# A graph attention kernel: full-height window picks, a loop body of two units, and reworked first and last stages

### What does this kernel compute?

```python
h = relu(layernorm(x))                       # (12500, 128)
q = h @ Wq.T + bq;  v = h @ Wv.T + bv        # nodes
k = edge_attr @ Wk.T + bk                    # (212500, 128)
qs, qd = q[src], q[dst]
in_m, out_m, diag_m = sum(qs*k), sum(qd*k), sum(qs*qd)     # per head
score = (segsoftmax(in_m/4, dst) + segsoftmax(out_m/4, dst)
         + segsoftmax(diag_m/4, dst)) * edge_weight ** lam
agg = segment_sum(score * v[dst], dst)
out = x + leaky_relu(agg @ Wo.T + bo, 0.1)
```

### What does the change do?

Picks: each window is loaded as 128 rows on 128 partitions (512 bytes each) in place of 64 partitions with two rows each (1,024 bytes), and a group's pick is four matmuls over 128 rows in place of eight over 64. The near rows of a unit come in one load in place of two. Two banks hold the keys in PSUM, in place of one, and one bank the picks, in place of two. Loop: the body holds two units, and the index, near, edge-feature and pa buffers are two deep in place of four; the rings of eight groups stay. Node stage: nine constants are loaded from ScalarE's queue; three elementwise steps on the destinations leave GpSimd, and VectorE does the like inside its loop on integers; two of the nine counts of last edges move to the start of the edge stage, and the indices of the first two units are loaded early. Result stage: four buffers of gathered state in place of two, no copying of offsets, and an unrolled loop.

```diff
--- before.py
+++ after.py
@@ -39,11 +39,9 @@
 NSUP = P // SUP
 GRP = 4
 NG = SUP // GRP
-QUAD = 4
-SLOT = 2
-WIDE = GRP // SLOT
-KP = P // SLOT
+PAIR = 2
 RING = 2 * NG
+RST = 4
 A = 3
 CH = A * H
 W1 = P + 1
...
-    near_tab = nc.dram_tensor("near_tab", (NSUP * SLOT, NCH, WIDE * NG, SLOT, P), BF16, kind="Internal").ap()
+    near_tab = nc.dram_tensor("near_tab", (NSUP, NCH, SUP, P), BF16, kind="Internal").ap()
...
+        rows_i = sb("rows_i", [P, 2, LB * P], I32)
+        le = sb("le", [P, LB, P])
+        idx_sb = sb("idx_sb", [P, PAIR, SUP], I32)
...
+        def count(dve, m):
+
+            dve.wait_ge(rows_in[m % 2], 16 * LB * (m // 2 + 1))
+            need(dve, rows_used, m)
+            nc.vector.tensor_tensor(le[:, :, :], rows_i[:, m % 2, :].rearrange("p (l i) -> p l i", i=P),
+                                    nid[:, m * LB:(m + 1) * LB].unsqueeze(2).to_broadcast([P, LB, P]), ALU.is_le
+                                    ).then_inc(le_ready, 1)
+            dve.wait_ge(le_ready, m + 1)
+            nc.vector.tensor_reduce(cnt[:, m * LB:(m + 1) * LB], le[:, :, :], AX_X, ALU.add).then_inc(rows_used, 1)
...
-            for a in range(NSUP * SLOT):
-                sp.dma_start(near_tab.rearrange("a c m s i -> a m c (s i)")[a],
-                             near[a * WIDE * NG:(a + 1) * WIDE * NG, :, :, :].rearrange("p c s i -> p c (s i)")
+            sp.wait_ge(near_ready, 1)
+            for a in range(NSUP):
+                sp.dma_start(near_tab.rearrange("a c m i -> a m c i")[a], near[a * SUP:(a + 1) * SUP, :, :]
...
+            act.dma_start(ident[:, :], env["ident_in"]).then_inc(consts, 16)
+            act.dma_start(wqv_sb[:, :], env["wqvT"]).then_inc(consts, 16)
+            act.dma_start(bqv_sb[:, :], env["bqv"].to_broadcast([P, 2 * F])).then_inc(consts, 16)
+            act.dma_start(lam_sb[:, :], env["lam"].to_broadcast([P, 1])).then_inc(consts, 16)
+            act.dma_start(nid[:, :], env["iota_in"]).then_inc(consts, 16)
+            act.dma_start(wk_sb[:, :], env["wkT"]).then_inc(consts, 16)
+            act.dma_start(bk_col[:, :], env["bk"]).then_inc(consts, 16)
+            act.dma_start(heads[:, :, :].rearrange("p g m -> p (g m)"), env["heads_in"]).then_inc(consts, 16)
+            act.dma_start(node_col[:, :], env["node_in"]).then_inc(consts, 16)
...
-            pool.wait_ge(dst_in, 32)
-            nc.gpsimd.tensor_copy(dst_f[:, :], dst_i[:, 0, :]).then_inc(pool_step, 1)
-            nc.gpsimd.tensor_copy(prev_f[:, :], dst_i[:, 1, :]).then_inc(pool_made, 1)
-            pool.wait_ge(pool_step, 1)
-
-            nc.gpsimd.tensor_tensor(rel[:, :].rearrange("p (c i) -> p c i", i=P),
-                                    dst_f[:, :].rearrange("p (c i) -> p c i", i=P),
-                                    dst_f[:, ::P].unsqueeze(2).to_broadcast([P, NCH, P]), ALU.subtract
-                                    ).then_inc(pool_step, 1)
-            pool.wait_ge(pool_step, 2)
-            for j in range(SLOT):
-                nc.gpsimd.tensor_scalar(near[:, :, j, :], by_chunk(rel[:, :]), float(j), None, ALU.subtract).then_inc(near_ready, 1)
-            batch(0)
-            batch(1)
-            for m in range(2, NB):
+            for m in range(NB):
...
+            def marks():
+
+                dve.wait_ge(dst_in, 16)
+                dve.wait_ge(prev_in, 16)
+                nc.vector.tensor_tensor(same[:, :], dst_i[:, 0, :], dst_i[:, 1, :], ALU.is_equal).then_inc(step, 1)
+                nc.vector.tensor_copy(nfirst[:, 1:2], dst_i[:, 0, 0:1]).then_inc(step, 1)
+                dve.wait_ge(step, 3)
+                nc.vector.tensor_scalar(pen, by_chunk(same[:, :]), -1.0, BIG, ALU.add, ALU.mult).then_inc(step, 1)
...
+                nc.vector.tensor_tensor(near[:, :, :], by_chunk(dst_i[:, 0, :]),
+                                        dst_i[:, 0, ::P].unsqueeze(2).to_broadcast([P, NCH, P]), ALU.subtract
+                                        ).then_inc(near_ready, 1)
...
             for w in range(1, NSTEP // 2):
                 pair(w, min(2, 2 * (NSTEP // 2 - 1 - w) - 1))
-                count(w - 1)
+                if w == 2:
+                    marks()
+                count(dve, w - 1)
             dve.wait_ge(step, 18)
             dve.wait_ge(power_ready, 1)
             nc.vector.tensor_tensor(att, by_chunk(power[:, :]), by_chunk(keep[:, :]), ALU.mult).then_inc(pa_ready, 1)
-            for m in range(NSTEP // 2 - 1, NB):
-                count(m)
...
-        ea_sb = sb("ea_sb", [P, QUAD, SUP * P])
-        idx_sb = sb("idx_sb", [P, QUAD, SUP], I32)
-        near_sb = sb("near_sb", [P, QUAD, WIDE * NG, SLOT * P], BF16)
+        ea_sb = sb("ea_sb", [P, PAIR, SUP * P])
+        near_sb = sb("near_sb", [P, PAIR, SUP, P], BF16)
         picked = sb("picked", [P, 2])
-        pa_sb = sb("pa_sb", [P, QUAD, A + 1, W1])
-        window = sb("window", [P, RING, WIDE, SLOT, F])
+        pa_sb = sb("pa_sb", [P, PAIR, A + 1, W1])
+        window = sb("window", [P, RING, GRP, F])
         onehot = sb("onehot", [P, 2, GRP * P])
...
-        k_ps = psum("k_ps", [P, GRP * P])
-        qd_ps = psum("qd_ps", [P, SLOT, 2 * WIDE, P])
+        k_ps = psum("k_ps", [P, 2, GRP * P])
+        qd_ps = psum("qd_ps", [P, GRP * P])
...
-            for q in range(QUAD):
+            for q in range(PAIR):
                 unit(0, q)
-            with eng.Fori(1, NQUAD - 1) as h:
-                for q in range(QUAD):
+            with eng.Fori(1, NPAIR - 1) as h:
+                for q in range(PAIR):
                     unit(h, q)
-            for q in range(QUAD):
-                unit(NQUAD - 1, q)
+            for q in range(PAIR):
+                unit(NPAIR - 1, q)
...
-                u = QUAD * h + q
-                need(sp, qs_turned, NG * (u - QUAD + 1))
-                sp.dma_start(idx_sb[:, q, :], idx[bass.ds(u, 1), :, :].rearrange("a p n -> (a p) n")
-                             ).then_inc(idx_in[q], 16)
-                need(sp, onehot_ready, NG * (u - QUAD + 1))
-                for half in range(SLOT):
-                    sp.dma_start(near_sb[half * KP:(half + 1) * KP, q, :, :].rearrange("p m i -> p (m i)"),
-                                 near_tab[bass.ds(u % NSUP * SLOT + half, 1), bass.ds(u // NSUP, 1), :, :, :].rearrange(
-                                     "a c m s i -> (a c) (m s i)").to_broadcast([KP, WIDE * NG * SLOT * P])
-                                 ).then_inc(near_in[q], 16)
-                need(sp, k_ready, NG * (u - QUAD + 1))
+                u = PAIR * h + q
+                if not isinstance(h, int) or h > 0:
+                    sp.wait_ge(qs_turned, NG * (u - PAIR + 1))
+                    sp.dma_start(idx_sb[:, q, :], idx[bass.ds(u, 1), :, :].rearrange("a p n -> (a p) n")
+                                 ).then_inc(idx_in[q], 16)
+                need(sp, onehot_ready, NG * (u - PAIR + 1))
+                sp.dma_start(near_sb[:, q, :, :].rearrange("p m i -> p (m i)"),
+                             near_tab[bass.ds(u % NSUP, 1), bass.ds(u // NSUP, 1), :, :].rearrange(
+                                 "a c m i -> (a c) (m i)").to_broadcast([P, SUP * P])).then_inc(near_in[q], 16)
+                need(sp, k_ready, NG * (u - PAIR + 1))
                 sp.dma_start(ea_sb[:, q, :], ea[bass.ds(u, 1), :, :].rearrange("a p n -> (a p) n")
                              ).then_inc(ea_in[q], 16)
                 for g in range(NG):
@@ -696,12 +689,9 @@
                         min_val=0, max_val=N, skip_runtime_bounds_check_because="dst is a node's number")
                     need(sp, qd_ready, NG * u + g - RING + 1)
                     for j in range(GRP):
-                        half, w = j // WIDE, j % WIDE
-                        sp.dma_start(window[half * KP:(half + 1) * KP, r, w, :, :],
-                                     q_tab[bass.ds(base[j], P), :].rearrange("(p s) f -> p s f", s=SLOT)
-                                     ).then_inc(window_in[r], 16)
-
-                need(sp, weighted_ready, u - QUAD + 1)
+                        sp.dma_start(window[:, r, j, :], q_tab[bass.ds(base[j], P), :]).then_inc(window_in[r], 16)
+
+                need(sp, weighted_ready, u - PAIR + 1)
                 sp.dma_start(pa_sb[:, q, :, :].rearrange("p k i -> p (k i)"),
                              pa_tab[bass.ds(u % NSUP * SUP, SUP), bass.ds(u // NSUP, 1), :].to_broadcast(
                                  [SUP, H, (A + 1) * W1])).then_inc(pa_in[q], 16)
...
-                need(pe, kd_ready, n)
+                need(pe, kd_ready, n - 1)
+                nc.tensor.matmul(k_ps[:, m % 2, :], wk_sb[:, :], ea_sb[:, p, g * GRP * P:(g + 1) * GRP * P],
                                  start=True, stop=True).then_inc(k_ready, 1)
...
-                for w_, s in itertools.product(range(WIDE), range(SLOT)):
-                    for half in range(SLOT):
-                        k = slice(half * KP, (half + 1) * KP)
-                        at = (w_ * SLOT + s) * P
```

(132 more changed lines are left out.)

112 lines of the change are left out of this document (55 added, 57 removed).

### Where does the old version spend its time?

One profiled execution on the slowest core, in us unless ns is written; L12 is line 12 of the kernel. 1 busy time (PEld: TensorE's weight loads), 2 busy tenths in 40 slices (PEclk: granted clock), 3 DMA queues, 4 the chain that ended last, 5 costly groups with the idle time before them and its releaser, 6 DMA issues. The chain is left out here.

```text
span 3674.3 us, 49521 instructions
## 1 busy us (share of the span) xinstructions
PE 2077.5 (57%) x14038; PEld 1140.8 (31%) x14038; DVE 1746.3 (48%) x2901; ACT 912.1 (25%) x1915; POOL 1802.5 (49%) x1874
## 2 busy tenths in 40 slices
PE   4435555566565565665555665665565556566534
PEld 3312323233332332333223332333332323333323
DVE  6524444454454444444444454454444445454545
ACT  3302222222222222222222222222222222222200
POOL 5555444454444454445445455454554444455164
PEclk8767777777787777777777777777777777777755
DMA  5554555455444554545455555554554445555144
GB/s 164 167 147 138 150 146 146 142 153 149 142 143 139 149 151 137 152 142 148 143 144 149 148 148 148 146 152 141 150 148 135 137 143 154 149 156 159 59 119 132
DMA packets 290945, 529.35 MB, mean 144 GB/s; under 512 B 82298, under 2 KB 196602, under 8 KB 277483
## 3 DMA queue, kind: packets, MB, share of 16 engines
q1 hardware_dynamic: 214186, 340.89, 32.3%
q0 software_dynamic: 59616, 119.35, 13.2%
q10 hardware_dynamic: 16992, 67.77, 4.7%
HBM read 442.73 MB, written 85.00 MB: 144 GB/s over the span
## 5 line engine op out<-in xcount | busy, mean ns | idle before, releaser
L728 POOL DMA_INDIRECT qsrc<-q_tab,idx_sb x1664 | 1588.2, 954 | 1629.4 <-DMA idx_sb<-in_idx 593.6
L951 DVE SCALAR_TENSOR_TENSOR prod<-k_ps,bk_col,kq 128x512 f32<-128x512 f32 x416 | 310.3, 746 | 1708.8 <-ACT kq L846 959.7
L852 ACT COPY kq<-qd_ps 128x512 f32<-128x512 f32 x416 | 243.6, 586 | 2053.9 <-remote 1434.4
L767 PE MATMUL k_ps<-ea_sb,wk_sb 128*128 128x512 f32 x832 | 574.2, 778 | 275.1 <-DVE prod L951 138.3
L780 PE MATMUL qd_ps<-onehot,window 64*128 64x128 f32 x6656 | 582.9, 324 | 225.1 <-ACT kq L852 141.0
L801 PE MATMUL t_ps<-ident,sums 128*128 128x128 f32 x936 | 194.2, 324 | 826.5 <-ACT rows L875 688.2
L780 PEld LDWEIGHTS qd_ps<-onehot,window 64*128 64x128 f32 x6656 | 492.7, 223 | 321.4 <-issue 319.7
L955 DVE TENSOR_TENSOR prod<-qs_ps,kq 128x1024 f32<-128x1024 f32 x416 | 505.4, 1215 | 0.0
L757 PE MATMUL lg_ps<-prod,heads 128*32 128x384 f32 x3328 | 398.6, 555 | 1.5 <-DVE prod L955 1.5
L801 PEld LDWEIGHTS t_ps<-ident,sums 128*128 128x128 f32 x936 | 119.4, 161 | 877.9 <-ACT rows L875 712.4
L846 ACT ACTIVATE kq<-k_ps,bk_col 128x512 f32<-128x512 f32 x416 | 286.5, 689 | 316.1 <-PE k_ps L767 151.1
(11 more groups left out here) (148 smaller groups left out, 1052.6 us busy)
## 6 DMA issues: line engine op xcount, KB each, us to landing
ea_sb<-in_ea SPq DMA_DIRECT2D x104, 1024.0 KB
window<-q_tab SPq DMA_DIRECT2D x1664, 64.0 KB
state<-rows ACTq DMA_DIRECT2D x104, 576.0 KB
near_sb<-near_tab SPq DMA_DIRECT2D x208, 256.0 KB
pa_sb<-pa_tab SPq DMA_DIRECT2D x104, 258.0 KB, 3.4
qsrc<-q_tab,idx_sb POOLq DMA_INDIRECT x1664
xs<-in_x SPq DMA_DIRECT2D x28, 448.0 KB
q_tab<-qs SPq DMA_DIRECT2D x14, 448.0 KB
```

The lines of the kernel that those rows point to most:

```text
L728: pool.indirect_dma_start(out=qsrc[:, r, j, :], out_offset=None, in_=q_tab, in_offset=bass.IndirectOffsetOnAxis(ap=idx_sb[:, q, g * GRP + ...
L767: nc.tensor.matmul(k_ps[:, :], wk_sb[:, :], ea_sb[:, p, g * GRP * P:(g + 1) * GRP * P], start=True, stop=True).then_inc(k_ready, 1)
L852: nc.scalar.copy(by_half(kq[:, m % 2, 1, :]), qd_ps[:, :, 0:WIDE, :]).then_inc(qd_copied, 1)
L951: nc.vector.scalar_tensor_tensor(out=prod[:, g % 2, 2, :], in0=k_ps[:, :], scalar=bk_col[:, 0:1], in1=kq[:, g % 2, 1, :], op0=ALU.add, op1 ...
```

### What were the times without the change?

| | |
|---|---|
| time, median of 3 runs | 3661.9 us (3641.25 to 3673.41) |
| the profiled execution's own time | 3676.11 us |
| its span | 3674.3 us |
| busy: PE, DVE, ACT, POOL | 57%, 48%, 25%, 49% of the span |
| mean granted TensorE clock | 0.752 |
| mean DMA rate | 144 GB/s |

### Faster or slower?

New time over old: 1.0194, so slower.

The changed kernel takes 3725.7 us (median of 10 runs, 3719.3 to 3746.5) where the kernel before takes 3660.2 us: the ratio is 1.0194, with a 95% interval of 1.0161 to 1.0227. It is slower by 1.9%.

The account below looks back on a forecast made before the run. The prediction took the edge loop to set the time, 3120 of 3674 us, filled out by waiting with no engine full. It summed 3662 + 100 - 60 to near 3700 us, range 3480 to 3850 us.

Parts of the forecast that it names:

- The seam, counted as +100 us: Edge loop: two-unit body adds 26 seams at 7.6 us each, 198 us; half counted, +100 us.
- strongest rival: Edge loop: smaller code is at hand at jumps, stage savings stand: 3580 us; faster by over 1% had chance 0.37.
- The outer stages, counted as -60 us: Result stage -35 us from closer gathers; node stage -25 us from earlier gathers and two counts handed off.
- The waits, left out of the sum: Edge loop: ScalarE's 14.95 us wait, ending 2.7 us after GpSimd's gathers, not plainly removed by the change; no size counted.
- SyncE's wait for the sums at two-deep pa buffers: Edge loop: a stall reaches the loads sooner; nothing counted beyond the range.
- The picks, counted as nothing: Edge loop: work kept, half as many matmuls over twice the rows; smaller window rows counted nothing beyond the range.

### Why the prediction had the right size for the wrong reasons

**The outcome.** The kernel is slower by 1.9% because the two-deep buffers cost more than everything else in the change gives. At full-height picks and a body of four, going from four to two buffers for each of a unit's loads (indices, near rows, edge features, pa rows) took the time from 0.8926 to 1.0255 of the kernel before, 14.9%. At four-deep buffers and a body of four, the full-height picks with their second key bank took it from 1.0072 to 0.8926, minus 11.4%, and the cheaper seam told of below is in that figure. The new node and result stages with the old loop cost 0.7%. The body of two units in place of four, at two-deep buffers, took it from 1.0255 to 1.0194. The product 1.0072 x 0.8862 x 1.1489 x 0.9941 is 1.019 by construction, since each factor is the ratio of two measured kernels on the way from one to the other.

**Why the depth costs.** With two pa buffers the load of a unit's pa rows waits for VectorE's sums of two units before, and SyncE, which issues everything in one order, can't issue the next unit's indices until then: it waited 549 us there between 600 and 3000 us of the trace, and not at all before. So GpSimd starts a unit's gathers later, finds the ring free, and issues 16 in one run of 20 us; before, the ring stopped it after 12, at 15 us. What TensorE has finished in such a run reaches the others late. In the changed kernel a pick ended at 2018.21 us by the profile, and ScalarE, idle, started its copy at 2030.05 us, 2.7 us after the run's last gather ended; before, the same was 2004.90 us, 2018.16 us and 2.7 us. GpSimd is held in the same way: in the kernel before it paused for a slot of the ring and went on at 2019.13 us, though TensorE's last turn of gathered rows ahead of that moment had ended at 2007.33 us. These are not single cases. Of the 75 waits of over 6 us that ScalarE had ahead of this copy between 600 and 3000 us in the kernel before, 55 ended 1.5 to 3.5 us after a run's last gather, and 15 inside a run; in the changed kernel it was 49 and 28 of 79. In both kernels ScalarE was busy for 16% of the time inside runs and 42% outside.

Both kernels issue 16 gathers a unit, so the time inside runs is nearly the same, and so are the two single waits above (14.95 and 14.50 us); what the depth changes is how the gathers are cut into runs. The price of it is 4.7 us a unit with full-height picks (32.0 against 27.3 us, at a body of four) and 4.5 us with half-height picks (35.8 against 31.3 us, the body of two included), close to the 5 us by which the long run grows. That lost lead is not what costs is shown by the kernel in which the gathers were held back by a stricter wait (a group waits for the turn of the group four before it, not eight), with two state buffers in place of four in the result stage: 3438.7 us, 0.9262 of before, with 104 runs of 12 or 4 gathers and 31 of 15 or 16, where the changed kernel has 75 of 15 or 16. That the length of the runs is the cause is argued from these counts and sums; no run sets the length alone. All four kinds of buffers were deepened together; which one matters was not tried alone, though SyncE's waits name pa.

**The seam, counted as +100 us: wrong.** The prediction took a loop seam to cost the same whatever the body holds. At a seam of the kernel before, 4.0 us pass between SyncE's pa load and its next index load (0.3 us elsewhere); in the changed kernel it is 0.7 us, and the instruction queue moved 15 packets in place of 137. Before, five of them fall in every turn of the body; in the changed kernel there is none between 341 and 3426 us. This was the case that the prediction named as its strongest rival, that the smaller code is at hand at the jump. With a body of four, full-height picks and two-deep buffers it was 21 packets and 0.8 us; with half-height picks it was 137 packets and 3.9 us at a body of four, and 15 packets and 0.7 us at a body of two. (With four-deep buffers, the body of four and full-height picks it was 21 packets and 1.4 us.) So the long gap at the jump goes with the many packets, and both came only with the body of four and the half-height picks together. Which engine's program outgrew what, no run shows. The Trainium skill says in Runtime: NRT & Kernel Launch, Terms, that each engine has an instruction memory of 32 to 128 KiB that is refilled in 16 KiB blocks; packets at every turn of the long body and none in the short one fit with that. The distances of index loads show more than the jump: every fourth is 34.6 us beside 29.9 us in the kernel before, but in the changed kernel every second is still 32.3 us beside 30.8 us, and 37.5 us beside 34.1 us with the half-height picks put back in it. Where that remainder comes from stays open. Measured as a whole, a body of two in place of four at two-deep buffers took 0.6% off (1.0255 to 1.0194), some 22 us, where +100 us was counted.

**The outer stages, counted as -60 us: wrong in sign.** The prediction added up GpSimd's issue time in the result stage and took the pauses between batches for loss. The stage went from 184 to 198 us. With four buffers GpSimd issued its gathers with hardly a break from 3534.4 to 3618.4 us, and the same lateness came in. The timeline of the changed kernel's result stage:

```profile
3597.76 1.09 DVE L1258 TENSOR_TENSOR hv<-vs,score_m 128x896 f32<-128x896 f32 x1 [2.86 <-DMA vs<-v_tab]
...
3603.77 3.36 PE L1204 MATMUL z_ps<-wo_sb,hvT 128*128 128x128 f32 x14 [21.80 <-issue]
...
3617.49 0.94 POOL L1187 DMA_INDIRECT st<-state,last_i  x1 [0.30 <-issue]
3623.13 1.09 DVE L1266 TENSOR_TENSOR z<-z_ps,bo_sb 128x896 f32<-128x896 f32 x1 [24.28 <-remote]
...
3628.76 0.95 POOL L1187 DMA_INDIRECT st<-state,last_i  x1 [10.32 <-DVE ratio L1247]
```

TensorE's products end at 3607.1 us by the profile; VectorE, idle for 24.28 us, starts on them at 3623.13 us, 4.7 us after the run of gathers ended. With two buffers the stage took 181.4 us. The longest run without a break there was of 35 gathers in the kernel before (184 us) and of 42 with two buffers (181.4 us), but of 63 in the changed kernel (198 us) and of 49 with the old edge loop and four buffers (200.5 us). The edge stage's first gather came 7.5 us later, not earlier; in all, the new stages with the old edge loop measured 1.0072 of before, +26 us.

**The waits, left out of the sum: this was the step that mattered.** The prediction saw a copy on ScalarE held for 14.95 us and resumed 2.7 us after the last gather of a run, and said that nothing in the change plainly takes it away. It named SyncE's wait for the sums at two-deep pa buffers as well, but counted nothing for it. The pairing that it wrote down is the one that the waits of the whole trace show, and the buffers' depth sets how long GpSimd's runs are. A price could have been had from the same trace: 16 gathers in a run in place of 12 are 5 us more a unit, 104 x 5 = 520 us or 14% as an estimate that counts nothing for the other four gathers, which had a run of their own; measured was 14.9%.

**The picks, counted as nothing: wrong.** TensorE's work in a pick is in fact unchanged (583 us busy before, 591 after). But with a body of two and two-deep buffers, full height of windows, near rows and picks is worth 8.4% at one key bank (1.1271 to 1.0325), and the second key bank 1.3% more (1.0325 to 1.0194). The 105,000 packets more took no more DMA time (1127 us for each DMA engine in the changed kernel, against 1183 us with the half-height picks put back). Why fewer, taller matmuls and loads shorten the waits by so much stays open.

So it was by luck that 3700 us came near 3725.7 us. Four steps were off: the term of +100 us for the shorter body was some -22 us, the one of -60 us was +26 us, and two of some 11 and 15% that were not in the sum nearly cancel.

### What carries over to other kernels?

When an engine stands idle with its input already finished, look at what else begins and ends with that wait before calling it unexplained; here it was the length of GpSimd's run of gathers, and a stricter wait on GpSimd, with two state buffers in place of four, made the kernel 9% faster. Before making buffers shallower, follow the single order in which the loading engine issues: one blocked load late in that order delays all that stand behind it. And a change with several parts should be measured in parts: the best of these kernels keeps the full-height picks and the four-deep buffers, at 0.8926 of before.

### What did the runs show of the hardware?

- While GpSimd issued indirect gathers without a break (one each 1.25 us), other engines saw what TensorE had finished up to 16 us after the end that the profile gives. In the same runs VectorE's results reached TensorE at once: a product ended at 2024.21 us and TensorE's transpose started at 2024.26 us. The DMA engines were busy for 0.30 of the time from 2018 to 2028 us and 0.05 from 2028 to 2032 us (the last two columns below are their share and GB/s, the one ahead of them the granted clock), so bandwidth is not what lacked. Which path is held up stays open. The Trainium skill says in Perfetto Trace Analysis, Tensor Engine Instruction (MATMUL, LD_WEIGHTS), that the reported end of a matmul is computed, and that the semaphore is updated only once PSUM has acknowledged the writes. The gap seen here lies behind the computed end; whether ahead of the semaphore's update or behind it, no run shows.

```profile
2018.00:2028.00 10.00, 2.67 (x15) 0.92 (x14) 2.54 (x4) 0.00 (x0) 7.23 (x8) 0.84 0.30 79
2028.00:2032.00 4.00, 1.13 (x5) 1.13 (x6) 0.74 (x2) 1.65 (x4) 0.00 (x0) 0.50 0.05 16
```

- Behind such a wait, with TensorE idle for 5.95 us, its granted clock was 0.50 (2028 to 2032 us; 1.2 GHz), and the pick that started at 2030.87 us took 2.07 us. At 2007 to 2012 us, with TensorE busy for 4.43 of 5 us, the clock was 1.00 (2.4 GHz) and a pick took 1.06 us.
- Loading 128 rows of 512 bytes in place of 64 pieces of 1,024 bytes took no more of the DMA engines' time: SyncE's queue took 1127 us of each engine for 318,000 packets, and 1183 us for 213,000 packets of about the same 340 MB. Over the eight kernels measured it is 1090 to 1127 us with full-height picks and 1183 to 1187 us with half-height ones.
